# Two chained conditioned attention layers on eight cores: statistics of x taken for each sequence alone, and four other reorderings

## The chip, the cores and the metric

The kernel runs on the 8 cores of one Trainium2 chip. Each core takes 4 of the 32 sequences and all of the weights; the cores exchange nothing. The metric is the device time in microseconds of the slowest core. Times inside a core are counted from its first instruction.

## The reference

Two layers work on x of 32 sequences x 128 positions x 512 features, each with a condition vector of 1024 values per sequence. Cut to what matters:

```
def layer(x, emb, mask, ...):                  # D = 512, H = 16 heads of 32
    xn = layernorm(x) * scale + bias
    q, k, v = xn @ Wq + bq, xn @ Wk + bk, xn @ Wv + bv
    # layer 0: softmax of q over a head's features, of k over positions;
    #          y = q @ (k^T v), head by head  (linear attention)
    # layer 1: y = softmax(q k^T + mask) v, head by head
    film_scale, film_shift = split(silu(emb) @ emb_W + emb_b)
    h = layernorm(y) * (1 + film_scale) + film_shift
    return x + silu(h) @ out_W + out_b
x = layer0(x, cond, mask_int)
x = layer1(x, cond, mask_float)
```

Both layer norms take mean and variance over the 512 features, so each position (one of the 128 partitions) has its own.

## The kernel before, in words

**Units.** A core works in four units: units 0 and 1 are the two pairs of sequences in layer 0, units 2 and 3 the same pairs in layer 1. Within a unit, `s` is the sequence (0 or 1). Every float32 product of a matrix with a weight is split into a rounded upper part and a lower remainder and takes three matmuls (upper x upper, upper x lower weight, lower x upper weight), so that a product of one sequence with a 512 x 512 weight is 8 upper matmuls (`upper_rows`) and 4 lower ones (`lower_rows`).

**Order of work.** There is no scheduler: each engine has a list of steps written out by hand, which it runs strictly in that order, and the engines meet through semaphores (`wait_ge`, `then_inc`). A step that waits holds everything behind it in the list of its engine. PE (TensorE) runs the matmuls and transposes; ACT (ScalarE) rounds upper parts, applies scale and bias, exponentials and tanh; DVE (VectorE) reads products out, takes statistics and maxima and forms lower parts; POOL (GpSimd) takes roots, forms lower parts of weights (`lower`) and masks v; SP (SyncE) issues nearly all DMAs.

**Weights.** 32 pieces of 512 KB (weights and embedding matrices, `raw<-stream`) pass through a ring of four buffers. SP issues piece i when piece i-4 has been used: a weight piece by its `lower`, an embedding piece by its matmuls (`embed(n, k)` takes pieces k and k+1 of layer n). SP's list holds `spread_k(0)` and `spread_q(0)`, the copies of k and q into the wide layouts `k_wide` and `q_wide`, between the last loads of the second layer's embedding: loads to piece 25, `spread_k(0)`, loads 26 to 29, `spread_q(0)`, loads 30 and 31.

**From layer 0 to layer 1 (unit 1 ends, unit 2 begins).** `out_add(0, s)` writes the new x of the first pair (DVE, L1329). `x_stats(2)` takes bn_stats of both sequences (L1145) and then aggregates both (L1149 to L1151). POOL's `root(2)` adds eps (L379), takes the power -0.5 (L381) of both as one 128x2 operand, and forms the shift of each (L385); in POOL's list it stands behind `lower(1, QW, 0)` (L422). ACT's `x_norm(2)` normalises both sequences (L519), then come `k_read(1, 0)` and `k_read(1, 1)` (L548), `q_read(1)` (L553), `x_scale(2)` (L509) and `x_upper(2)` (L531). PE's `turn_x(2)` transposes both (L750), and `k1(0, 0)` (L794) starts when `x_upper(2)` is done. The transposed softmax of q of unit 1 (`turn_q(1)`) goes into PSUM buffer `bank_a`, which the v product of unit 1 and `k1` use too, so that `turn_q(1)` follows `v_rows(1, 1)` and its read, and `k1(0, 0)` waits for `q_read(1)`.

**Within unit 1 and 2.** PE's list around the embedding of layer 1 reads: `q1(0, 0)`, `turn_y(1, 0)`, `turn_y(1, 1)` (L899), `embed(1, 0)`, `embed(1, 2)` (L934), `q1(0, 1)`, `v_rows(2, 0)` (L769, L774), `embed(1, 4)`, `out_rows(1, 0)`, `out_rows(1, 1)` (L913, L918), `embed(1, 6)`, four `rough` products, `turn_embedding(1)`, four more `rough`, `v_rows(2, 1)`, `turn_max(0)` (L990), `turn_x(3)`, then the scores of the first pair (L1002). The `rough` products give the maxima of the softmax (DVE, L1256), two buffers' worth ahead of DVE; `turn_max` needs all eight maxima, `split_shift` (DVE, L1263 and L1265) forms the shift from it, and the first scores wait for that. ACT's and DVE's lists run the tail of unit 1 (z, tanh, u, upper and lower part of u) between the upper and lower parts of k and q of unit 2 (`k_upper`, `q_upper` on ACT, `k_lower`, `q_lower` on DVE, L1242).

**Second pair in layer 1.** `rough(1, n)`, `v_rows_end(3, 1)`, `turn_max(1)`, `out_rows(2, 0)`, then the scores of the second pair.

Of the kernel before, what the change touches and what calls it, by code (L numbers as in the profile page):

```python
# [22 lines left out]
ALU = mybir.AluOpType  # L23
# [53 lines left out]
def pair(u):  # L77
    return u % PAIRS
# [20 lines left out]
def build():  # L99
# [14 lines left out]
    with ExitStack() as ctx:  # L114
# [259 lines left out]
        def _(pool):  # L374
            def root(u):

                need(pool, x_normed, 2 * u)
                pool.wait_ge(moments_done, u + 1)
                nc.gpsimd.tensor_tensor(out=rstd[:], in0=moments[:, :, 1], in1=eps[:], op=ALU.add).then_inc(eps_added, 1)  # L379
                pool.wait_ge(eps_added, u + 1)  # L380
                nc.gpsimd.tensor_tensor(out=rstd[:], in0=rstd[:], in1=power[:], op=ALU.pow).then_inc(rstd_done, 1)  # L381
                if u > 0:
                    pool.wait_ge(rstd_done, u + 1)
                    for s in range(2):
                        nc.gpsimd.tensor_scalar(x_shift[:, s:s + 1], moments[:, s, 0:1], rstd[:, s:s + 1], -1.0,  # L385
                                                ALU.mult, ALU.mult).then_inc(x_shift_done, 1)

# [63 lines left out]
            pool.wait_ge(consts_done, 2)  # L451
            root(0)
            lower(0, VW, 0)
            lower(0, VW, 1)
            root(1)
            k_scale(0, 0)
# [21 lines left out]
            v_mask(0, 0)  # L478
            root(3)
            v_mask(0, 1)  # L480
# [13 lines left out]
        def _(act):  # L494
# [16 lines left out]

            def x_norm(u):

                act.wait_ge(x_shift_done, 2 * u)
# [3 lines left out]
                for s in range(2):  # L518
                    nc.scalar.activation(x_rows[:, :, s], res[:, pair(u), s].rearrange("p (c d) -> p c d", c=C), ACT.Identity,  # L519
                                         scale=rstd[:, s:s + 1], bias=x_shift[:, s:s + 1]).then_inc(x_normed, 1)  # L520

# [132 lines left out]
            clear_wide(q_wide[:, 0, C - 1])  # L654
            x_norm(1)
            q_expose(0, 0)
# [49 lines left out]
            x_norm(3)  # L706
            x_scale(3)
# [29 lines left out]
        def _(pe):  # L737
# [4 lines left out]

            def turn_x(u):

                pe.wait_ge(x_normed, 2 * u + 2)
                if u == 1:
                    pe.wait_ge(q_shifted, 2)
                for c in range(C):
                    for s in range(2):
                        last = nc.tensor.transpose(x_bank(u)[:, c // 2, (c % 2) * PT + s * T:(c % 2) * PT + (s + 1) * T],  # L750
                                                   x_rows[:, c, s], ident[:])
                    if c % 2:
                        last.then_inc(x_turned, 1)
# [112 lines left out]
            def turn_q(p):  # L866
                pe.wait_ge(q_exped, 2 * p + 2)
                pe.wait_ge(v_read, 2 * p + 2)
                for s in range(2):
                    for c in range(C):  # L870
                        last = nc.tensor.transpose(bank_a[:, s, c * T:(c + 1) * T], q_exp[:, s, c * P:(c + 1) * P], ident[:])
                last.then_inc(q_turned, 1)
# [261 lines left out]
        def _(dve):  # L1134
            link = chained(dve, chain)

            def x_stats(u):
                if u < PAIRS:
                    dve.wait_ge(x_in[u], 16)
                else:  # L1140
                    dve.wait_ge(out_read, 2 * (u - PAIRS) + 2)
                for s in range(2):
                    if (u, s) == (0, 1):
                        dve.wait_ge(x_second_in, 16)
                    nc.vector.bn_stats(stats[:, s, :], res[:, pair(u), s, :]).then_inc(stats_done, 1)  # L1145
                dve.wait_ge(stats_done, 2 * u + 2)
                if u > 1:
                    dve.wait_ge(x_shift_done, 2 * (u - 1))
                nc.vector.memset(idle[:], 0.0)  # L1149
                for s in range(2):  # L1150
                    last = nc.vector.bn_aggr(moments[:, s, :], stats[:, s, :])  # L1151
                last.then_inc(moments_done, 1)

            def x_norm(u):
                dve.wait_ge(rstd_done, u + 1)
                for s in range(2):
                    nc.vector.tensor_scalar(x_rows[:, :, s], res[:, pair(u), s].rearrange("p (c d) -> p c d", c=C),
                                            moments[:, s, 0:1], rstd[:, s:s + 1],
# [421 lines left out]
```

## Time and profile before

| what | us |
|---|---|
| time, median of 2 runs | 193.22 (193.02 to 193.42) |
| the profiled execution's own time | 192.04 |
| span of its slowest core (core 5), first to last instruction | 190.5 |
| span of the other cores | 187.4 to 189.0 |
| PE busy on core 5 | 172.9 (91% of the span) |
| DVE, ACT, POOL busy on core 5 | 116.5, 85.2, 66.6 |
| DMA queue of SP, share of 16 engines' time | 45.0% |

The rows below are from core 5 unless they say otherwise. A timeline's row gives start, duration, engine, line, operation, output<-input, count, and in brackets how long the engine was idle before it and what released it. A row of the chain gives start, duration and what the chain that ended last ran through. A row of waits gives who waited for whom, the sum of the waits, how many, and the longest.

### The profile page before, as it was taken

Reading aid. Unit: us, or ns where it says so; the run is one execution under the profiler, and the core shown is the slowest. Engines: PE = TensorE matmul, PEld = TensorE weight load, DVE = VectorE, ACT = ScalarE, POOL = GpSimd, SP = SyncE. Lnnn points to the kernel's source line nnn. Section 1 sums busy time; section 2 is a strip of 40 time slices with the busy share of each in tenths; the row PEclk is TensorE's granted clock in tenths of the full one; section 3 lists DMA queues with packets and bytes.
Section 4 is the critical chain, followed back from the end, with each engine's and each line's share of the span. In section 5 each row is a group of like instructions: output and inputs, shape, how many; then the busy total and the mean of one; then the engine's idle time right before and its main releaser. Section 6 shows DMA issues by size and latency. Waiting matters only on the chain.

```text
span 190.5 us, 3550 instructions; the slowest of 8 cores (187.4 to 190.5 us)
## 1 busy us (share of the span) xinstructions
PE 172.9 (91%) x1096; PEld 140.9 (74%) x1096; DVE 116.5 (61%) x270; ACT 85.2 (45%) x130; POOL 66.6 (35%) x96
## 2 busy tenths in 40 slices
PE   6938999999999996799994999999999998999893
PEld 6937957668987885789591857778999756788671
DVE  5558998465587983478645187903137895124781
ACT  4669937164855543933441013746324500443340
POOL 7300297900689278193602020207542202001100
PEclk9985899999999999999999999999999999999999
DMA  7799868269563503315579992000004280100012
GB/s 121 218 299 328 239 246 255 89 207 276 169 158 109 163 15 110 110 53 169 118 200 249 160 193 80 3 0 0 3 0 110 53 172 0 55 0 3 0 57 110
DMA packets 12476, 23.36 MB, mean 123 GB/s; under 512 B 1189, under 2 KB 7333, under 8 KB 12330
## 3 DMA queue, kind: packets, MB, share of 16 engines
q1 hardware_dynamic: 12168, 23.09, 45.0%
q8 instruction: 9, 0.15, 0.3%
q14 instruction: 9, 0.07, 0.2%
q10 hardware_dynamic: 290, 0.05, 0.1%
HBM read 18.94 MB, written 1.05 MB: 105 GB/s over the span
## 4 chain that ended last, share of the span: by engine, by line
PE 64%; DMA 13%; DVE 8%; issue 5%; ACT 5%; POOL 1%; SPq 1%; DVEq 0%; POOLq 0%; ACTq 0%
DMA raw<-stream 13%; PE bank_a L794 12%; PE bank_b L769 4%; PE bank_y L1027 4%; PE bank_t L934 3%; PE bank_a L1002 3%; PE bank_y L913 3%; PE bank_b L1002 3%; PE bank_b L794 3%; PE bank_b L913 3%; PE bank_t L1027 3%; PE bank_a L769 2%; PE bank_y L899 2%; PE bank_b L774 2%; PE bank_b L918 1%
## 5 line engine op out<-in xcount | busy, mean ns | idle before, releaser
L422 POOL TENSOR_TENSOR w_lo<-raw,w_hi 128x512 fp32r<-128x512 f32 x24 | 30.8, 1310 | 37.7 <-ACT w_hi L502 26.8
L794 PE MATMUL bank_a<-xT_hi,w_hi 128*128 128x256 f32 x64 | 17.3, 308 | 4.6 <-ACT xT_hi L531 4.6
L502 ACT CAST w_hi<-raw 128x1024 fp32r<-128x1024 f32 x16 | 16.3, 1045 | 8.4 <-DMA raw<-stream 5.8
L794 PE MATMUL bank_a<-xT_hi,w_lo 128*128 128x256 f32 x64 | 16.7, 300 | 0.0
L794 PEld LDWEIGHTS bank_a<-xT_hi,w_hi 128*128 128x128 f32 x64 | 12.9, 208 | 4.9 <-issue 4.9
L428 POOL TENSOR_TENSOR v<-v,cols_sb 128x512 f32<-128x512 f32 x4 | 4.5, 1116 | 29.8 <-DVE v L1226 29.8
L794 PEld LDWEIGHTS bank_a<-xT_hi,w_lo 128*128 128x128 f32 x64 | 12.9, 208 | 0.2 <-issue 0.2
L611 ACT ACTIVATE prob<-bank_a,score_off 128x512 f32<-128x512 f32 x8 | 5.5, 688 | 15.1 <-PE bank_a L1006 15.0
L1305 DVE TENSOR_SCALAR yz<-bank_y,film 128x128 f32<-128x128 f32 x28 | 9.6, 407 | 3.5 <-PE bank_y L899 3.3
L794 PE MATMUL bank_a<-xT_lo,w_hi 128*128 128x256 f32 x64 | 10.9, 294 | 0.2
L934 PE MATMUL bank_t<-raw,cond_pad 128*32 128x512 f32 x64 | 8.3, 602 | 2.9 <-DMA raw<-stream 2.7
L408 POOL TENSOR_TENSOR res<-res,wide_rows 128x512 f32<-128x512 f32 x8 | 10.5, 1345 | 0.0
L391 POOL TENSOR_TENSOR y_rstd<-y_moments,eps 128x1 f32<-128x1 f32 x8 | 1.6, 196 | 25.2 <-DVE y_moments L1291 25.2
L1279 DVE RECIPROCAL y_sum<-bank_y 128x16 f32<-128x16 f32 (+1 forms) x5 | 1.2, 237 | 14.6 <-PE bank_y L1027 13.3
L741 PE MATMUL bank_a<-ident 128*128 128x128 f32 x48 | 8.0, 342 | 1.9 <-POOL ident L438 1.9
L769 PE MATMUL bank_a<-w_hi,xT_hi 128*128 128x512 f32 x24 | 9.7, 404 | 0.0
L794 PEld LDWEIGHTS bank_a<-xT_lo,w_hi 128*128 128x128 f32 x64 | 9.2, 200 | 0.6 <-issue 0.6
L769 PE MATMUL bank_a<-w_lo,xT_hi 128*128 128x512 f32 x24 | 9.4, 392 | 0.0
L1242 DVE SCALAR_TENSOR_TENSOR kT<-bank_a,cols_sb,kT 128x256 fp32r<-128x256 f32 x8 | 3.5, 480 | 9.6 <-ACT kT L591 9.6
L741 PEld LDWEIGHTS bank_a<-ident 128*128 128x128 f32 x48 | 7.7, 254 | 1.9 <-issue 1.9
L585 ACT CAST u_hi<-yz 128x512 fp32r<-128x512 f32 (+1 forms) x10 | 5.2, 534 | 8.5 <-DVE yz L1314 8.5
L1027 PE MATMUL bank_y<-v,prob 128*128 128x99 f32 x64 | 8.7, 279 | 0.0
(197 smaller groups left out, 466.2 us busy)
## 6 DMA issues: line engine op xcount, KB each, us to landing
raw<-stream SPq DMA_DIRECT2D x32, 512.0 KB, 5.8
q_wide<-qT SPq DMA_DIRECT2D x8, 256.0 KB, 6.9
wide_rows<-wide SPq DMA_DIRECT2D x1, 1024.0 KB, 13.9
k_wide<-kT SPq DMA_DIRECT2D x8, 128.0 KB, 2.9
out<-res SPq DMA_DIRECT2D x4, 256.0 KB, 2.0
res<-x SPq DMA_DIRECT2D x2, 256.0 KB, 3.0
res<-x SPq DMA_DIRECT2D x1, 512.0 KB, 11.1
cols_sb<-cols ACTq DMA_DIRECT2D x1, 46.0 KB, 8.0
```

The lines of the kernel that those rows point to most:

```text
L408: nc.gpsimd.tensor_tensor(out=res[:, pair(u), s], in0=res[:, pair(u), s], in1=wide[:, n], op=ALU.add).then_inc(res_biased, 1)
L422: nc.gpsimd.tensor_tensor(out=w_lo[:, m, 2 * h + j], in0=raw[:, slot_of(i), j * D:(j + 1) * D], in1=w_hi[:, m, 2 * h + j].bitcast(F32), op ...
L502: nc.scalar.copy(w_hi[:, m, 2 * h:2 * h + 2].rearrange("p c d -> p (c d)"), raw[:, slot_of(i)]).then_inc(w_upper, 1)
L611: nc.scalar.activation(prob[:, n % 4].rearrange("p h t -> p (h t)"), chunk_bank[n % 4], ACT.Exp, bias=score_off[:, k:k + 1]).then_inc(exp_ ...
L741: nc.tensor.matmul(bank_a[:, 1, 0:P], ident[:], ident[:], start=True, stop=True)
L769: nc.tensor.matmul(out, lhs_hi(c, s), w[:, m, c, :], start=(c == 0 and w is w_hi), stop=False)
L794: return nc.tensor.matmul(out, w[:, m, c, f * P:(f + 1) * P], x[:, c].rearrange("p s t -> p (s t)"), start=start, stop=stop)
L913: nc.tensor.matmul(out, u_hi[:, s, c, :], w[:, OW, c, :], start=(c == 0 and w is w_hi), stop=False)
L934: last = nc.tensor.matmul(bank_t[tile * DH:(tile + 1) * DH, 0], cond_pad[:, k + j, :], raw[:, slot_of(pieces[j]), h * D:(h + 1) * D], star ...
L1002: nc.tensor.matmul(bank, kT[:, ks, c, s, :], q_wide[:, qs, c, s].rearrange("p h t -> p (h t)"), start=(k == 0), stop=False)
L1027: last = nc.tensor.matmul(bank[:, c // 2, k * V1:(k + WIDE) * V1], prob[:, n % 4, h, :], v1[:, s, c * HC + h:c * HC + h + WIDE, :].rearran ...
L1305: last = nc.vector.tensor_scalar(z[:, s, c], z_bank(u, s, c), film[:, layer(u), 0, c, n:n + 1], film[:, layer(u), 1, c, n:n + 1], ALU.mult ...
```

## The change

1. The statistics of x, the root, the shift, the normalisation and the transposes are done for one sequence at a time (`x_stats(u, s)`, `root(u, s)`, `x_norm(u, s)` on ACT, `turn_x(u, s)`), each with its own count on the semaphores. DVE's list has `x_stats(2, 0)` between `out_add(0, 0)` and `out_add(0, 1)`, and likewise for unit 3; POOL's `root(2, s)` moves ahead of `lower(1, QW, 0)`.
2. q of unit 1 is transposed into `bank_t`, ahead of `v_rows(1, 1)`; ACT's `q_read(1)` moves between the two normalisations of unit 2, ahead of `k_read`; `k1(0, 0)` waits for the read of v instead.
3. `embed(1, 0)` and `embed(1, 2)` move ahead of `turn_y(1, s)`; `out_rows(1, 0)` moves ahead of `embed(1, 4)`. On ACT `q_upper(0, 1)` and on DVE `q_lower(0, 0)` and `q_lower(0, 1)` move behind steps of the tail of unit 1.
4. `v_rows(2, 1)` keeps only its upper matmuls ahead of `turn_max(0)`; the lower ones follow it.
5. Half of the upper matmuls of `out_rows(2, 0)` (`out_begin`) move ahead of `turn_max(1)`; the rest (`out_end`) follow it.

```diff
+        def q_bank(p):
+            return (bank_a, bank_t)[p]
...
-            def root(u):
-                need(pool, x_normed, 2 * u)
-                pool.wait_ge(moments_done, u + 1)
-                nc.gpsimd.tensor_tensor(out=rstd[:], in0=moments[:, :, 1], in1=eps[:], op=ALU.add).then_inc(eps_added, 1)
-                pool.wait_ge(eps_added, u + 1)
-                nc.gpsimd.tensor_tensor(out=rstd[:], in0=rstd[:], in1=power[:], op=ALU.pow).then_inc(rstd_done, 1)
+            def root(u, s):
+                need(pool, x_normed, 2 * (u - 1) + s + 1)
+                pool.wait_ge(moments_done, 2 * u + s + 1)
+                nc.gpsimd.tensor_tensor(out=rstd[:, s:s + 1], in0=moments[:, s, 1:2], in1=eps[:, 0:1], op=ALU.add).then_inc(eps_added, 1)
+                pool.wait_ge(eps_added, 2 * u + s + 1)
+                nc.gpsimd.tensor_tensor(out=rstd[:, s:s + 1], in0=rstd[:, s:s + 1], in1=power[:, 0:1], op=ALU.pow).then_inc(rstd_done, 1)
...
             k_scale(1, 1)
+            root(2, 0)
+            root(2, 1)
             lower(1, QW, 0)
-            root(2)
             lower(1, QW, 1)
...
             v_mask(0, 0)
-            root(3)
+            root(3, 0)
+            root(3, 1)
             v_mask(0, 1)
...
-            x_norm(2)
+            x_norm(2, 0)
+            q_read(1)
+            x_norm(2, 1)
             k_read(1, 0)
             k_read(1, 1)
-            q_read(1)
             x_scale(2)
...
             q_upper(0, 0)
             tanh(1, 0)
             tanh(1, 1)
-            q_upper(0, 1)
             u_upper(1, 0)
             u_upper(1, 1)
+            q_upper(0, 1)
...
-            def turn_x(u):
-                pe.wait_ge(x_normed, 2 * u + 2)
-                if u == 1:
+            def turn_x(u, s):
+                pe.wait_ge(x_normed, 2 * u + s + 1)
+                if u == 1 and s == 0:
                     pe.wait_ge(q_shifted, 2)
+                if u >= PAIRS and s == 0:
+                    pe.wait_ge(out_read, 2 * (u - PAIRS) + 2)
                 for c in range(C):
-                    for s in range(2):
-                        last = nc.tensor.transpose(...)
-                    if c % 2:
+                    last = nc.tensor.transpose(...)
+                    if s == 1 and c % 2:
                         last.then_inc(x_turned, 1)
...
-                if (u, s) != (UNITS - 1, 1):
+                if layer(u) == 0 or s == 0:
                     v_rows_end(u, s)
...
             def turn_q(p):
                 pe.wait_ge(q_exped, 2 * p + 2)
-                pe.wait_ge(v_read, 2 * p + 2)
+                if p == 0:
+                    pe.wait_ge(v_read, 2)
+                else:
+                    pe.wait_ge(y_read, 2)
...
+            def out_begin(u, s):
+                pe.wait_ge(uhi_done, tail_count(u, s))
+                if pair(u) == 0 and s == 0:
+                    weights_ready(pe, layer(u), OW)
+                for c in range(C // 2):
+                    for w in (w_hi, w_lo):
+                        nc.tensor.matmul(out_bank(u, s), u_hi[:, s, c, :], w[:, OW, c, :], start=(c == 0 and w is w_hi), stop=False)
+
+            def out_end(u, s):
+                for c in range(C // 2, C):
+                    for w in (w_hi, w_lo):
+                        nc.tensor.matmul(out_bank(u, s), u_hi[:, s, c, :], w[:, OW, c, :], start=False, stop=False)
+                pe.wait_ge(ulo_done, tail_count(u, s))
+                for c in range(C):
+                    last = nc.tensor.matmul(out_bank(u, s), u_lo[:, s, c, :], w_hi[:, OW, c, :], start=False, stop=(c == C - 1))
+                last.then_inc(out_done, 1)
...
             def k1(p, h):
                 if p == 0:
-                    pe.wait_ge(qT_done, PAIRS)
+                    pe.wait_ge(v_read, 2 * PAIRS)
...
             out_rows(0, 1)
+            turn_q(1)
             v_rows(1, 1)
             turn_k(1)
-            turn_q(1)
-            turn_x(2)
+            turn_x(2, 0)
+            turn_x(2, 1)
...
             q1(0, 0)
+            embed(1, 0)
+            embed(1, 2)
             turn_y(1, 0)
             turn_y(1, 1)
-            embed(1, 0)
-            embed(1, 2)
             q1(0, 1)
             v_rows(2, 0)
+            out_rows(1, 0)
             embed(1, 4)
-            out_rows(1, 0)
             out_rows(1, 1)
             embed(1, 6)
...
             v_rows(2, 1)
             turn_max(0)
-            turn_x(3)
+            v_rows_end(2, 1)
+            turn_x(3, 0)
+            turn_x(3, 1)
...
             v_rows_end(3, 1)
+            out_begin(2, 0)
             turn_max(1)
-            out_rows(2, 0)
+            out_end(2, 0)
...
-            def x_stats(u):
+            def x_stats(u, s):
...
+                    dve.wait_ge(out_read, 2 * (u - PAIRS) + s + 1)
+                nc.vector.bn_stats(stats[:, s, :], res[:, pair(u), s, :]).then_inc(stats_done, 1)
+                dve.wait_ge(stats_done, 2 * u + s + 1)
+                if u > 1:
+                    dve.wait_ge(x_shift_done, 2 * (u - 2) + s + 1)
+                nc.vector.memset(idle[:], 0.0)
+                nc.vector.bn_aggr(moments[:, s, :], stats[:, s, :]).then_inc(moments_done, 1)
...
             out_add(0, 0)
+            x_stats(2, 0)
             out_add(0, 1)
-            x_stats(2)
+            x_stats(2, 1)
...
             z_form(1, 0)
-            q_lower(0, 0)
             z_form(1, 1)
             u_form(1, 0)
-            q_lower(0, 1)
+            q_lower(0, 0)
             u_form(1, 1)
             u_lower(1, 0)
             u_lower(1, 1)
+            q_lower(0, 1)
...
             out_add(1, 0)
+            x_stats(3, 0)
             out_add(1, 1)
-            x_stats(3)
+            x_stats(3, 1)
```

## Rows read from the trace of the kernel before

**Rows 1.** Spans and granted clock of the cores, two of the eight.

```profile
core 4: 189.0 us, clock 0.980
core 5: 190.5 us, clock 0.982
```

**Rows 2.** Waits of PE on core 5: us in total, times, longest.

```profile
PE bank_a L794 <- ACT xT_hi L531: 4.6, 2, 3.7
PE bank_t L934 <- DMA raw<-stream: 2.7, 2, 2.5
...
PE bank_b L750 <- ACT xt L519: 1.5, 1, 1.5
...
PE bank_b L990 <- DVE shift_q L1256: 0.8, 1, 0.8
...
PE bank_y L899 <- ACT yz L524: 0.2, 1, 0.2
```

**Rows 3.** Waits of PE on core 4.

```profile
PE bank_t L934 <- DMA raw<-stream: 1.5, 2, 0.8
```

**Rows 4.** Chain that ended last, 70 to 82 us: start, us, what.

```profile
70.94 1.30 DVE stats L1145 x2
...
74.27 0.28 POOL x_shift L385
...
75.46 0.80 ACT xt L519
...
77.31 1.00 ACT q_expT L553
...
79.32 0.63 ACT xT_hi L531
...
80.18 1.18 PE bank_a L794 x8
```

**Rows 5.** Timeline of POOL, 66 to 84 us.

```profile
69.81 2.56 POOL L422 TENSOR_TENSOR w_lo<-raw,w_hi 128x512 fp32r<-128x512 f32 x2
```

**Rows 6.** Timeline of all engines, 80 to 90 us: POOL's root of y.

```profile
87.84 0.19 POOL L391 TENSOR_TENSOR y_rstd<-y_moments,eps 128x1 f32<-128x1 f32 x1 [1.66 <-DVE y_moments L1291]
...
88.89 0.26 POOL L398 TENSOR_SCALAR y_shift<-y_moments,y_rstd 128x1 f32<-128x1 f32 x1 [0.17 <-POOL y_rstd L394]
```

**Rows 7.** Chain that ended last, 93 to 104 us.

```profile
93.00 1.04 PE bank_t L934 x8
...
94.53 8.51 DMA raw<-stream
```

**Rows 8.** Timeline of DVE, 91 to 103 us.

```profile
98.96 0.88 DVE L1242 SCALAR_TENSOR_TENSOR qT<-bank_b,cols_sb,qT 128x256 fp32r<-128x256 f32 x2 [2.68 <-ACT qT L591]
```

**Rows 9.** Timeline of SP's DMA issues, 83 to 131 us.

```profile
83.79 2.79 SPq L321 DMA_DIRECT2D raw<-stream  x2
...
94.10 3.53 SPq L321 DMA_DIRECT2D raw<-stream  x4
99.94 4.06 SPq L339 DMA_DIRECT2D q_wide<-qT  x4
```

**Rows 10.** Tiles raw (issue, then landing) and q_wide (landing).

```profile
L321 SPq DMA_DIRECT2D raw<-stream x32: 327/328/4248, 2.0 to 108.7; - x32
...
DMA to landing us min/median/max: 3.1/5.8/12.8
...
DMA to landing us min/median/max: 3.6/6.9/13.8
```

**Rows 11.** Timeline of DVE, 107 to 120 us: the last two of the first eight maxima.

```profile
116.25 1.28 DVE L1256 TENSOR_REDUCE shift_q<-bank_a 128x4 f32<-128x512 f32 x2
```

**Rows 12.** Chain that ended last, 115 to 121 us.

```profile
115.80 1.81 PE bank_t L769 x8
...
119.75 0.94 PE bank_a L1002 x3
```

**Rows 13.** Chain that ended last, 158 to 162 us.

```profile
158.98 2.02 PE bank_y L913 x8
```

More of the change, by code:

```diff
@@ L374, in _ @@
         def _(pool):
[L375 to L381 removed]
+            def root(u, s):
[4 more added lines that the diff above has]
+                nc.gpsimd.tensor_tensor(out=rstd[:, s:s + 1], in0=rstd[:, s:s + 1], in1=power[:, 0:1], op=ALU.pow).then_inc(rstd_done, 1)
                 if u > 0:
[L383 to L386 removed]
+                    pool.wait_ge(rstd_done, 2 * u + s + 1)
+                    nc.gpsimd.tensor_scalar(x_shift[:, s:s + 1], moments[:, s, 0:1], rstd[:, s:s + 1], -1.0,
+                                            ALU.mult, ALU.mult).then_inc(x_shift_done, 1)
             def y_root(u, s):
@@ L451, in _ @@
             pool.wait_ge(consts_done, 2)
-            root(0)
+            root(0, 0)
+            root(0, 1)
             lower(0, VW, 0)
             lower(0, VW, 1)
-            root(1)
+            root(1, 0)
+            root(1, 1)
             k_scale(0, 0)
@@ L510, in x_scale, with x_norm @@
                                          scale=col(base + NS, c), bias=col(base + NB, c)).then_inc(x_scaled_a, 1)
-            def x_norm(u):
-                act.wait_ge(x_shift_done, 2 * u)
+            def x_norm(u, s):
+                act.wait_ge(x_shift_done, 2 * (u - 1) + s + 1)
                 act.wait_ge(xlo_done, 2 * u)
@@ L517, in x_norm @@
                     act.wait_ge(emb_turned, u - 1)
-                for s in range(2):
-                    nc.scalar.activation(x_rows[:, :, s], res[:, pair(u), s].rearrange("p (c d) -> p c d", c=C), ACT.Identity,
-                                         scale=rstd[:, s:s + 1], bias=x_shift[:, s:s + 1]).then_inc(x_normed, 1)
+                nc.scalar.activation(x_rows[:, :, s], res[:, pair(u), s].rearrange("p (c d) -> p c d", c=C), ACT.Identity,
+                                     scale=rstd[:, s:s + 1], bias=x_shift[:, s:s + 1]).then_inc(x_normed, 1)
             def y_norm(u, s):
@@ L654, in _ @@
             clear_wide(q_wide[:, 0, C - 1])
-            x_norm(1)
+            x_norm(1, 0)
+            x_norm(1, 1)
             q_expose(0, 0)
@@ L701, in _ @@
             tanh(1, 1)
-            q_upper(0, 1)
             u_upper(1, 0)
             u_upper(1, 1)
+            q_upper(0, 1)
             copy_embedding(1)
-            x_norm(3)
+            x_norm(3, 0)
+            x_norm(3, 1)
             x_scale(3)
@@ L741, in keep_warm @@
                     nc.tensor.matmul(bank_a[:, 1, 0:P], ident[:], ident[:], start=True, stop=True)
-            def turn_x(u):
-                pe.wait_ge(x_normed, 2 * u + 2)
-                if u == 1:
+            def turn_x(u, s):
+                pe.wait_ge(x_normed, 2 * u + s + 1)
+                if u == 1 and s == 0:
                     pe.wait_ge(q_shifted, 2)
+                if u >= PAIRS and s == 0:
+                    pe.wait_ge(out_read, 2 * (u - PAIRS) + 2)
                 for c in range(C):
-                    for s in range(2):
-                        last = nc.tensor.transpose(x_bank(u)[:, c // 2, (c % 2) * PT + s * T:(c % 2) * PT + (s + 1) * T],
-                                                   x_rows[:, c, s], ident[:])
-                    if c % 2:
+                    last = nc.tensor.transpose(x_bank(u)[:, c // 2, (c % 2) * PT + s * T:(c % 2) * PT + (s + 1) * T],
+                                               x_rows[:, c, s], ident[:])
+                    if s == 1 and c % 2:
                         last.then_inc(x_turned, 1)
@@ L867, in turn_q @@
                 pe.wait_ge(q_exped, 2 * p + 2)
-                pe.wait_ge(v_read, 2 * p + 2)
+                if p == 0:
+                    pe.wait_ge(v_read, 2)
+                else:
+                    pe.wait_ge(y_read, 2)
                 for s in range(2):
                     for c in range(C):
-                        last = nc.tensor.transpose(bank_a[:, s, c * T:(c + 1) * T], q_exp[:, s, c * P:(c + 1) * P], ident[:])
+                        last = nc.tensor.transpose(q_bank(p)[:, s, c * T:(c + 1) * T], q_exp[:, s, c * P:(c + 1) * P], ident[:])
                 last.then_inc(q_turned, 1)
@@ L1034, in _ @@
             keep_warm(WARM_START)
-            turn_x(0)
+            turn_x(0, 0)
+            turn_x(0, 1)
             pe.wait_ge(valid_done, 1)
@@ L1047, in _ @@
             v_rows(0, 1)
-            turn_x(1)
+            turn_x(1, 0)
+            turn_x(1, 1)
             turn_k(0)
@@ L1135, in _, with x_norm @@
             link = chained(dve, chain)
-            def x_stats(u):
+            def x_stats(u, s):
                 if u < PAIRS:
-                    dve.wait_ge(x_in[u], 16)
+                    dve.wait_ge(x_second_in if (u, s) == (0, 1) else x_in[u], 16)
                 else:
-                    dve.wait_ge(out_read, 2 * (u - PAIRS) + 2)
-                for s in range(2):
[L1143 to L1156, printed above, removed]
+                    dve.wait_ge(out_read, 2 * (u - PAIRS) + s + 1)
[5 more added lines that the diff above has]
+                nc.vector.bn_aggr(moments[:, s, :], stats[:, s, :]).then_inc(moments_done, 1)
+            def x_norm(u):
+                for s in range(2):
+                    dve.wait_ge(rstd_done, 2 * u + s + 1)
                     nc.vector.tensor_scalar(x_rows[:, :, s], res[:, pair(u), s].rearrange("p (c d) -> p c d", c=C),
@@ L1402, in _ @@
             nc.vector.memset(pick_off[64:97].bitcast(F32), 1.0).then_inc(picks_cleared, 1)
-            x_stats(0)
+            x_stats(0, 0)
+            x_stats(0, 1)
             dve.wait_ge(mask_cols_in, 16)
@@ L1421, in _ @@
             masks()
-            x_stats(1)
+            x_stats(1, 0)
+            x_stats(1, 1)
             k_shift(0, 1)
```

2 lines of the change are left out of this document (1 added, 1 removed).

## Prediction

> **What bounds the kernel now.** I read the spans of the cores first: core 5 takes 190.5 us, the next one, core 4, 189.0 [rows 1], so the slowest core stands alone by 1.5. The profiled execution took 192.04, which is 1.54 more than its span; the median shown is 193.22, another 1.2 above. I work on the profiled execution and subtract the fall from the median.
>
> Then the page: PE is busy for 91% of the span and carries most of the chain, so time is won only where PE waits or where it repeats less work. No matmul is removed here. The list of PE's waits therefore gives the most that can be won [rows 2]: the wait of 3.7 at the start (for rounded x, behind the first weights) is not touched by the change; what is left is 0.9 of the same entry and 1.5 for ACT's normalised x, both between unit 1 and unit 2, 2.5 for a weight piece at `embed(1, 4)`, and 0.8 at `turn_max(1)`. The change has an edit at each of these places, and one more ahead of the first scores. On core 4 the waits for pieces are 1.5 in two, none over 0.8 [rows 3]: the 2.5 is core 5's own.
>
> **The change part by part.**
>
> *Unit 0 and 1, statistics.* Each unit gets one more add and power on POOL and one more wait on DVE. In unit 0 the transposed x is ready long before ACT has rounded the first weights, and PE waits 3.7 for that [rows 2]; this covers it, and without the cover it would cost the 0.3 to 0.8 that a second root takes. In unit 1 PE never waits for `turn_x` (ACT xt has one wait in the list, that of unit 2). Cost 0.
>
> *From unit 1 to unit 2.* The chain of before [rows 4] runs: statistics of both from 70.94 to 72.24, POOL's root and shifts to 74.55, two normalisations to 76.26, two reads of k, `q_read` for 1.00, scaling, `x_upper` to 79.95, `k1` at 80.18. After the change:
>
> - The first sequence's statistics start before `out_add(0, 1)`, which still had to wait for PE. Its root takes 1.31 on POOL, by the same three instructions on one column for y (87.84 to 89.15) [rows 6]; it ends about when the second's moments are there.
> - The second root also takes about 1.31. DVE ends the second's moments some 0.15 later than before (one more wait), POOL's narrower root and single shift give back about 0.4: the second shift stands at 74.3 instead of 74.55. I take 0.2 earlier (bounds: 0.3 later to 0.5 earlier).
> - While this runs, ACT does the first normalisation and `q_read(1)`, 0.80 + 1.00; from about 72.6 they end at 74.4, when the second shift arrives. So only one normalisation, 0.80, stands behind the last shift instead of two. It ends at about 75.3 instead of 76.26: 0.9 won.
> - `q_read` no longer stands between `k_read` and `x_scale`: 1.00 won. It can move because q now goes into `bank_t`, which was last read by y of unit 0 long before. PE's work stays the same: the eight transposes change places with `v_rows(1, 1)`, whose read by DVE comes 1.0 later and is waited for by nobody until `v_times_k(1, 1)`.
>
> Together 1.9; less 0.1 for small waits I take 1.8 (bounds 0.9, if `q_read` still delays the second normalisation by its length, and 2.3, PE's two waits there, 1.5 and 0.9, nearly whole).
>
> What pays for it is queued on POOL: `lower(1, QW, 0)` ran from 69.81 with its pair of 2.56 [rows 5]; behind the two roots it starts at 74.4, 4.6 later, and the second half 2.6 later. Pieces 22 and 23 are issued that much later, by 77 and 80. `lower(1, VW, 0)` waits for ACT's rounding, which moves up with `x_upper`, so pieces 24 and 25, issued from 83.79 to 86.6 [rows 9], come some 1.5 earlier: the last issue at 84.9.
>
> *The embedding of layer 1.* In the old clock less 1.8: PE used to run `turn_y(1, 0)`, wait 0.2 for `turn_y(1, 1)` [rows 2], then do the embeds from 93.00 [rows 7]. Now the embeds go first, some 1.5 ahead in that clock, so from 89.7, with pieces 24 and 25 due at 84.9 + 5.8, the median landing [rows 10], which is 90.7, as `embed(1, 2)` starts. The 0.2 goes. Pieces 26 and 27, whose issue waited for the first embed until 94.10 [rows 9], go 3.3 earlier, at about 90.8, right behind the copies into `k_wide`.
>
> Then `out_rows(1, 0)` takes the place of `embed(1, 4)`. Before, that embed waited 2.5 for piece 27, which took 8.51 from its issue [rows 7]. Twelve matmuls, about 2.7 (eight in 1.81 [rows 12], four half of it), now lie in that gap. Are they ready? Before, u of unit 1 was late because DVE had `q_lower(0, 1)` ahead of it and sat idle 2.68 for ACT's `q_upper(0, 1)` [rows 8]. In the new lists this stands behind `u_lower(1, 1)`; z starts 1.9 later than before in that clock, but the 2.68 and the 0.88 behind it are out of the way, so that the upper part of u is there a microsecond or more before PE asks and the lower part about half a microsecond before its matmuls. So all of the 2.5 goes; if u were late, 0.5 would come back.
>
> *Ahead of the first scores.* DVE used to take both bn_stats (1.30) after the last `out_add`; now one. The maxima start and end 0.65 earlier, relative to `out_rows(1, 1)`: before, the last ended at 117.53 [rows 11]. `turn_max(0)` stands behind eight instead of twelve matmuls, and the four lower ones (0.9) and `turn_x(3)` (0.9) run while DVE splits the shift, 0.66. The scores, at 119.75 before [rows 12], start at 117.53 - 0.65 + 0.15 + 0.27 + 1.8 = 119.1 in that clock: 0.6 won (bounds 0 and 0.9).
>
> *Second pair.* PE waits 0.8 for the maxima before `turn_max(1)` [rows 2]. Four of the eight upper matmuls of `out_rows(2, 0)`, half of 2.02 [rows 13], go there. Their u and weights are ready long before. Won 0.8; the last 0.2 delays `turn_max` a little, which costs nothing since `out_end` covers the split.
>
> *Sum.* Core 5: 1.8 + 0.2 + 2.5 + 0.6 + 0.8 = 5.9, to 184.6. Core 4 has the same without the 2.5, with some 0.7 instead [rows 3]: 4.1, to 184.9, and is then the slowest. The slowest span falls from 190.5 to 184.9, by 5.6: 193.22 - 5.6 = 187.6.
>
> **The rivals.**
>
> *The DMA queue does not move up.* Pieces 26 to 29 and the copies into `q_wide` share SP's queue behind the copies into `k_wide`; four issues that cost 0.33 each when nothing holds them [rows 10] took 3.53 [rows 9], so the queue was full. If they land only 1.8 earlier, with `k_wide`, then `embed(1, 6)`, which PE now asks for 4.5 earlier (1.8 + 0.2 + 2.5), finds piece 29 up to 2.7 late. The `q_wide` copies go out at the same time as before, about 99.9, since `q_lower(0, 1)` moved back in the list as much as the clock moved up; their longest landing was 13.8 [rows 10], from a last issue near 103, so 116 to 117, where the scores are now due at 119.75 - 5.1 = 114.6. Either costs about 1.6 (they overlap): 189.2. Against it: before, the copies ran against pieces 27 to 29; now these are ahead of them.
> The Trainium skill, DMA: Bandwidth & Descriptors, section Queues, rings and completion order, has each DMA engine consume the descriptors of one queue in ring order, so an earlier issue would not overtake `k_wide`. By that rule alone this rival's 189.2 would be the time; the four issues of 3.53 agree with a queue that fills, but the row does not show where the landing is set.
>
> *The measured runs had no such stall.* The 2.5 is one core's in one execution. If the slowest core of the measured runs owed its time to something else, only 1.8 + 0.2 + 0.6 + 0.8 = 3.4 falls: 189.8. For it: core 4; against it: core 5, which sets the profiled time, has it.
>
> *Slower: the embeds stall in front of `turn_y`.* Before, the transposes stood ahead of the embeds and went on while pieces were late; now everything in PE's list stands behind piece 25. It is issued at about 84.9; with the longest landing of any piece, 12.8 [rows 10], it comes at 97.7 instead of 90.7 and PE loses 7.0: 187.6 + 7.0 = 194.6. It decides from 11.4 after the issue on (5.6 lost), against a median of 5.8. Against it: PE's list has no long wait there now, with the same pieces issued 1.5 later [rows 2].
>
> *The split does not do what it says:* if ACT gets the second shift 1 later (POOL busy at the roots beside DVE's statistics), the transition wins 0.8 instead of 1.8: 188.6, inside the forecast's own range.
>
> **How the numbers follow.** Forecast 187.6, chance 0.63, own range 186.5 to 189.1 (the bounds of the transition, -0.5 and +0.9, and of the scores, -0.3 and +0.6; below that 0.3 if core 5's whole 5.9 counts). DMA queue 0.16 (189.2), no stall 0.15 (189.8), slower 0.04 (194.6); 0.02 elsewhere. The range 186.3 to 189.9 (0.2 is what the two runs lie off their median) leaves out the slower case and part of each other's edges. A measurement of this kernel tells about 2% from no change, that is below 189.36 or above 197.1: faster takes the forecast and most of the DMA rival, 0.76; within 2%, the rest of it, the no-stall case and most of the slower one, 0.22; slower by over 2%, 0.02.
>
> **What would show it.** After: no wait of PE for ACT's xt over 0.6 at `turn_x(2)`; `k1(0, 0)` at about 78.4 on a core like core 5; `embed(1, 4)` behind `out_rows(1, 0)` with no wait for a piece; the first scores at about 114.6; no wait at `turn_max(1)`; all core spans within 1.5 of each other below 185.5. A wait of PE at `embed(1, 2)` or `embed(1, 6)` for a piece, or of the first scores for `q_wide`, would show the rivals. A second shift later than 74.6 would prove the transition wrong.

## The result, and the profile after

The changed kernel takes 189.56 us (median of 11 runs) where the kernel before takes 192.36 on the same chip: ratio 0.9875, 95% interval 0.983 to 0.9921. On the 193.22 of the prediction that is a fall of 2.4 us, where 5.6 were forecast. The profiled execution took 189.88, with a slowest span of 188.3. The ratios compare the means of undisturbed executions, so they need not be the quotient of the medians beside them; in all four runs of one experiment below, e2_qw_after_x, six or all of the eight cores held a lower clock (means of 0.87 to 0.90), so its time is not compared and only its stages are read.

Spans and granted clock of TensorE (1.00 is the 2.4 GHz level, 0.50 the 1.2 GHz one) of the cores after, three of the eight:

```profile
core 4: 188.3 us, clock 0.973
core 5: 186.9 us, clock 0.973
...
core 7: 185.5 us, clock 0.972
```

Beside [rows 1], core 5 has lost 3.6, and core 4, now the slowest, only 0.7. Core 5 reached unit 1's k product at 45.89 in this execution and at 46.00 before, so it can be followed start by start, against the prediction's clock too. Its waits of PE after (us in total, times, longest):

```profile
PE bank_a L804 <- ACT xT_hi L537: 3.0, 1, 3.0
PE bank_a L804 <- DVE xT_lo L1211: 2.5, 2, 2.2
...
PE bank_b L760 <- ACT xt L525: 0.5, 1, 0.5
```

Of [rows 2] the wait of 2.5 for a piece, the one for the maxima at `turn_max(1)`, the one for ACT's yz, the second one for ACT's `xT_hi` (0.9) and two thirds of the one for ACT's xt are gone. A new one has come: 2.2 for DVE's `xT_lo`. The timeline of PE on core 5 after, the instructions at which stages begin:

```profile
45.89 0.36 PE L804 MATMUL bank_a<-xT_hi,w_hi 128*128 128x256 f32 x1
...
78.37 0.36 PE L804 MATMUL bank_a<-xT_hi,w_hi 128*128 128x256 f32 x1 [0.26 <-DVE xT_hi L1206]
...
81.73 0.71 PE L804 MATMUL bank_a<-xT_lo,w_hi 128*128 128x256 f32 x4 [2.18 <-DVE xT_lo L1211]
...
84.19 2.08 PE L904 MATMUL bank_y<-attn,q_expT 128*128 128x132 f32 x8
86.06 1.29 PE L904 MATMUL bank_t<-attn,q_expT 128*128 128x132 f32 x8
87.10 0.36 PE L804 MATMUL bank_a<-xT_hi,w_hi 128*128 128x256 f32 x1
...
117.23 0.95 PE L1034 MATMUL bank_a<-q_wide,kT 128*128 128x512 f32 x3
...
158.14 0.85 PE L1034 MATMUL bank_a<-q_wide,kT 128*128 128x512 f32 x3
```

`k1(0, 0)` starts at 78.37, where the prediction had 78.4. Its second matmul group then waits 2.18, and `k1(0, 1)` starts 8.73 after `k1(0, 0)`. In the trace of before these two starts are 80.18 [rows 4] and 85.70, 5.52 apart:

```profile
83.91 1.14 PE L891 MATMUL bank_y<-attn,q_expT 128*128 128x132 f32 x8 [0.28 <-DVE attn L1235]
84.88 1.06 PE L891 MATMUL bank_t<-attn,q_expT 128*128 128x132 f32 x8
85.70 0.36 PE L794 MATMUL bank_a<-xT_hi,w_hi 128*128 128x256 f32 x1
```

DVE on core 5 in this stretch, first before, then after (start, us):

```profile
77.58 1.00 DVE L1166 TENSOR_SCALAR xt<-bank_b,cols_sb 128x256 f32<-128x256 f32 x2 [3.93 <-PE bank_b L750]
78.68 0.43 DVE L1173 CAST xT_hi<-xt 128x512 fp32r<-128x512 f32 x1
80.04 0.69 DVE L1175 TENSOR_TENSOR xT_lo<-xt,xT_hi 128x512 fp32r<-128x512 f32 x1 [0.93 <-ACT xT_hi L531]
80.64 0.68 DVE L1178 TENSOR_TENSOR xT_lo<-xt,xT_hi 128x512 fp32r<-128x512 f32 x1
81.25 2.41 DVE L1235 COPY attn<-bank_y 32x128 f32<-32x128 f32 x8
```

```profile
76.15 0.99 DVE L1199 TENSOR_SCALAR xt<-bank_b,cols_sb 128x256 f32<-128x256 f32 x2 [1.71 <-PE bank_b L760]
77.25 0.98 DVE L1206 CAST xT_hi<-xt 128x512 fp32r<-128x512 f32 x1
78.14 1.78 DVE L1208 TENSOR_TENSOR xT_lo<-xt,xT_hi 128x512 fp32r<-128x512 f32 x1
79.84 1.75 DVE L1211 TENSOR_TENSOR xT_lo<-xt,xT_hi 128x512 fp32r<-128x512 f32 x1
81.51 2.40 DVE L1268 COPY attn<-bank_y 32x128 f32<-32x128 f32 x8
```

The same instructions of the same shape take 0.98, 1.78 and 1.75 instead of 0.43, 0.69 and 0.68: 2.71 longer in three. Those that read PSUM (the scaling from `bank_b`, the copies from `bank_y`) keep their time. What is different beside them is POOL. Before, between two stretches of `lower` instructions (lowers, for short), POOL did nothing from 77.00 to 81.03:

```profile
74.50 2.50 POOL L422 TENSOR_TENSOR w_lo<-raw,w_hi 128x512 fp32r<-128x512 f32 x2
81.03 5.15 POOL L422 TENSOR_TENSOR w_lo<-raw,w_hi 128x512 fp32r<-128x512 f32 x4 [4.04 <-ACT w_hi L502]
```

After, the two displaced halves of `lower(1, QW, ...)`, two instructions each, fill that gap, and POOL runs eight lowers without a pause from 74.20 on:

```profile
73.98 0.26 POOL L388 TENSOR_SCALAR x_shift<-moments,rstd 128x1 f32<-128x1 f32 x1 [0.17 <-POOL rstd L385]
74.20 11.00 POOL L425 TENSOR_TENSOR w_lo<-raw,w_hi 128x512 fp32r<-128x512 f32 x8
```

Seen one by one, five of these eight take 1.27 to 1.29, about as long as the two before (2.50 in all). The other three, those that start at 77.89, 79.33 and 81.00, take 1.48, 1.71 and 1.73; in each of them one of DVE's three parts of x ends. So both engines stretch while both work on operands in SBUF. The three parts of x end at 78.23, 79.92 and 81.59, each 0.3 to 0.6 after a lower ends (77.94, 79.37, 81.04).

By the Trainium skill, SBUF — State Buffer, section SBUF: two separate sides, VectorE and GpSimd share one pair of ports; an instruction of VectorE with two inputs in SBUF (or in a mode that uses two ports) or one of GpSimd holds it as a lock to its end, and the other engine stands still meanwhile. The trace agrees for DVE: the 1.09 that the first `xT_lo` takes longer is under the 1.27 of one lower, and DVE ends just behind POOL each time. For POOL it agrees in part: the three lowers lose 1.1 together, less than the 1.8 that DVE's three parts take alone.

The wait has a second price. Stretches of core 5 (us, busy time of PE, PEld, DVE, ACT, POOL, then PEclk, the granted clock, DMA share, GB/s), before and after:

```profile
82.00:84.00 2.00, 1.72 (x15) 1.54 (x14) 1.57 (x6) 0.28 (x1) 2.00 (x3) 1.00 0.00 0
84.00:86.00 2.00, 2.00 (x18) 2.00 (x19) 1.23 (x4) 0.56 (x2) 2.00 (x2) 1.00 0.51 158
```

```profile
82.00:84.00 2.00, 2.00 (x16) 2.00 (x15) 1.82 (x7) 0.00 (x0) 2.00 (x3) 0.77 0.18 59
84.00:86.00 2.00, 2.00 (x10) 1.96 (x10) 0.56 (x2) 0.84 (x2) 1.20 (x1) 0.50 0.73 252
```

Behind the wait the granted clock falls to 0.50, the 1.2 GHz level: the eight products into `bank_y` that took 1.14 before (83.91) now take 2.08 (84.19). All eight cores of after show this fall, none of before in that stretch.

Start to start on core 5, in us, one execution of each kernel (e2 apart, whose later stages ran at another clock). The columns run from unit 1's k product to `k1(0, 0)`, from there to `k1(0, 1)`, to the first scores, to the second pair's scores, and to the last matmul:

| kernel | to k1(0,0) | to k1(0,1) | to first scores | to second scores | to the end |
|---|---|---|---|---|---|
| before | 34.2 | 5.5 | 34.1 | 42.0 | 25.2 |
| after | 32.5 | 8.7 | 30.1 | 40.9 | 25.2 |
| e1 | 33.3 | 5.5 | 30.1 | 40.9 | 25.2 |
| e3 | 32.5 | 7.6 | 30.1 | 40.9 | 25.2 |
| e5 | 34.2 | 6.7 | 32.4 | 42.0 | 25.1 |
| e6 | 33.0 | 5.5 | 30.1 | 40.9 | 25.2 |
| e7 | 33.3 | 5.5 | 30.1 | 40.9 | 25.2 |
| e8 | 33.3 | 5.5 | 30.5 | 42.0 | 25.2 |
| e9 | 33.0 | 5.5 | 30.1 | 40.4 | 25.4 |

After less before, from unrounded starts: -1.7, +3.2, -3.9, -1.1, 0, in sum -3.5; the other 0.1 of core 5's fall lies ahead of unit 1's k product. The other cores agree within 0.4 in each column of after; of before only the third column differs between cores, from 31.5 to 34.1, with the waits for pieces. So each place that the change aims at gives about what was forecast or more, and one place that it doesn't aim at takes 3.2 back.

### The profile page after: what moved, and what is told of

The parts are those of the page before. It is cut to its first block, busy times and chain, and to the rows that moved or that the text cites. A ratio compares the mean times of both kernels' runs of the same rounds, so it can differ in the third digit from the quotient of the medians.

```text
span 188.3 us, 3600 instructions; the slowest of 8 cores (185.5 to 188.3 us)
## 1 busy us (share of the span) xinstructions
PE 172.9 (92%) x1096; PEld 142.3 (76%) x1096; DVE 120.6 (64%) x274; ACT 85.3 (45%) x130; POOL 70.2 (37%) x104
## 4 chain that ended last, share of the span: by engine, by line
PE 69%; DVE 9%; DMA 9%; issue 6%; ACT 3%; SPq 1%; POOL 1%; DVEq 0%; POOLq 0%; ACTq 0%
PE bank_a L804 14%; DMA raw<-stream 9%; PE bank_b L804 6%; PE bank_b L779 4%; PE bank_y L1059 4%; PE bank_t L966 4%; PE bank_b L1034 3%; PE bank_a L1034 3%; PE bank_t L1059 3%; PE bank_y L912 2%; PE bank_a L779 2%; PE bank_y L945 2%; PE bank_b L784 2%; DVE xT_lo L1211 1%; PE bank_y L904 1%
## 5 line engine op out<-in xcount | busy, mean ns | idle before, releaser
L425 POOL TENSOR_TENSOR w_lo<-raw,w_hi 128x512 fp32r<-128x512 f32 x24 | 31.8, 1355 | 34.4 <-ACT w_hi L509 23.2
L804 PE MATMUL bank_a<-xT_hi,w_hi 128*128 128x256 f32 x64 | 18.0, 314 | 4.1 <-ACT xT_hi L537 3.8
L804 PE MATMUL bank_a<-xT_hi,w_lo 128*128 128x256 f32 x64 | 17.9, 315 | 0.0
L804 PEld LDWEIGHTS bank_a<-xT_hi,w_hi 128*128 128x128 f32 x64 | 13.5, 215 | 4.4 <-issue 4.4
L804 PE MATMUL bank_a<-xT_lo,w_hi 128*128 128x256 f32 x64 | 11.8, 312 | 2.8 <-DVE xT_lo L1211 2.8
L804 PEld LDWEIGHTS bank_a<-xT_hi,w_lo 128*128 128x128 f32 x64 | 13.9, 222 | 0.2 <-issue 0.2
L804 PEld LDWEIGHTS bank_a<-xT_lo,w_hi 128*128 128x128 f32 x64 | 10.0, 217 | 3.1 <-issue 3.1
L750 PE MATMUL bank_a<-ident 128*128 128x128 f32 x48 | 7.4, 324 | 1.9 <-POOL ident L441 1.9
L585 ACT ACTIVATE z_tanh<-yz 128x512 f32<-128x512 f32 (+1 forms) x10 | 5.4, 545 | 7.4 <-DVE yz L1338 7.3
```

The source lines that it names most:

```text
L425: nc.gpsimd.tensor_tensor(out=w_lo[:, m, 2 * h + j], in0=raw[:, slot_of(i), j * D:(j + 1) * D], in1=w_hi[:, m, 2 * h + j].bitcast(F32), op ...
L585: nc.scalar.activation(z_tanh[:, s, at], z[:, s, at], ACT.Tanh).then_inc(tanh_done, 1)
L750: nc.tensor.matmul(bank_a[:, 1, 0:P], ident[:], ident[:], start=True, stop=True)
L804: return nc.tensor.matmul(out, w[:, m, c, f * P:(f + 1) * P], x[:, c].rearrange("p s t -> p (s t)"), start=start, stop=stop)
```

## The experiments

The theory, P in the quoted texts: the two halves of `lower(1, QW, ...)`, pushed behind the roots, run on POOL beside DVE's parts of x and make them slow; PE waits, and the clock falls after the wait. Its rivals: the lost time belongs to the statistics, the roots or the moved `q_read` themselves; or the fall of the clock alone is the loss. All ratios are against the kernel before on the same chip.

**e1_qw0_first**: the change, with one POOL step put back.

```diff
+            lower(1, QW, 0)
             root(2, 0)
             root(2, 1)
-            lower(1, QW, 0)
             lower(1, QW, 1)
```

> The changed kernel with one part undone: POOL's lower(1, QW, 0) stands ahead of the two roots of unit 2 again, lower(1, QW, 1) behind them. Theory P (POOL's lower of a weight beside DVE's x_parts(2) makes DVE's instructions on two SBUF operands slow, PE waits for xT_lo, and the wait lets TensorE's clock fall): lower(1, QW, 1) now ends near 77.5, before xT_lo; both xT_lo instructions take 0.69 instead of 1.78 and 1.75, PE waits under 0.5 for them, the clock stays at its upper level between 75 and 95, and from the first to the second half of k1 it is 5.5 instead of 8.6. The transition starts k1 some 0.5 to 1.2 later than the changed kernel. Time about 187.2, ratio to before 0.975. Rival Q (x_parts is late and the clock falls because of the new order on ACT and PE, POOL has no part in it): the slow instructions and the fall of the clock remain, time 190 or more, ratio 0.988 to 0.993.

Measured: 186.17 against 190.47, ratio 0.9767 (0.9715 to 0.982), 2.1 us better than the change by the ratios. DVE, then POOL, on core 5:

```profile
76.84 0.43 DVE L1206 CAST xT_hi<-xt 128x512 fp32r<-128x512 f32 x1
77.73 0.69 DVE L1208 TENSOR_TENSOR xT_lo<-xt,xT_hi 128x512 fp32r<-128x512 f32 x1 [0.47 <-ACT xT_hi L537]
78.34 0.69 DVE L1211 TENSOR_TENSOR xT_lo<-xt,xT_hi 128x512 fp32r<-128x512 f32 x1
```

```profile
68.41 2.53 POOL L425 TENSOR_TENSOR w_lo<-raw,w_hi 128x512 fp32r<-128x512 f32 x2
...
73.46 2.49 POOL L425 TENSOR_TENSOR w_lo<-raw,w_hi 128x512 fp32r<-128x512 f32 x2
78.72 5.15 POOL L425 TENSOR_TENSOR w_lo<-raw,w_hi 128x512 fp32r<-128x512 f32 x4 [2.77 <-ACT w_hi L509]
```

The lower in front of the roots holds them up, which costs 0.8 of the transition (33.3 instead of 32.5). But POOL is free from 75.95 to 78.72, while DVE splits x (but for the last 0.3); the durations of before are back, the stage is 5.5 again on all eight cores and the clock doesn't fall there. Statistics, roots and `q_read` are as in the change, only later, so they aren't the cause.

**e3_busy_wait**: the change, with PE kept at work through the wait. This adds ten products of `ident`, the identity matrix, with itself into a free bank (20 instructions in the trace).

```diff
+                if first_of == 2:
+                    pe.wait_ge(qT_done, PAIRS)
+                    for _ in range(10):
+                        nc.tensor.matmul(bank_t[:, 1, 0:P], ident[:], ident[:], start=True, stop=True)
```

> The changed kernel with ten products of the identity with itself, into a part of bank_t that nobody reads, between the upper and the lower matmuls of the first block of k1, where PE waits for xT_lo: it adds work and takes none away. This tells the clock's share from the wait's. Theory P: xT_lo still takes 1.78 and 1.75; PE is busy in the wait, the clock does not fall between 75 and 95, and first to second half of k1 is 7.5 instead of 8.6; time about 188.5, ratio 0.982. Rival Q (the clock's fall is the answer to something before k1): it falls all the same, 8.6 or more, time 189.6 or more.

Measured: 187.17, ratio 0.9817 (0.9766 to 0.9868). PE on core 5, then two of its stretches of 2 us on core 0 as in the tables above:

```profile
78.48 2.39 PE L823 MATMUL bank_t<-ident 128*128 128x128 f32 x20
80.83 0.71 PE L804 MATMUL bank_a<-xT_lo,w_hi 128*128 128x256 f32 x4
```

```profile
82.00:84.00 2.00, 1.70 (x16) 1.53 (x14) 1.63 (x6) 0.23 (x1) 2.00 (x3) 1.00 0.28 49
84.00:86.00 2.00, 2.00 (x18) 2.00 (x19) 1.18 (x4) 0.60 (x2) 1.00 (x1) 1.00 0.55 221
```

DVE is as slow as in the change (`xT_lo` 1.77 and 1.75), yet the clock stays at 1.00 on all cores and the stage is 7.6. So of the 3.2 lost on core 5, about 1.1 is the clock after the wait and 2.1 (7.6 less 5.5) the wait itself. The rival that the clock alone is the loss falls.

**e5_before_qw1_late**: the kernel before, with the second half of `lower(1, QW, ...)` alone held back until DVE has scaled x.

```diff
             root(2)
+            pool.wait_ge(x_scaled_v, 6)
             lower(1, QW, 1)
```

> The kernel before with one wait added: POOL's lower(1, QW, 1) waits until DVE has scaled x of unit 2, so that it runs beside x_parts(2); nothing else differs. Theory P: of DVE's x_parts(2) at least one instruction of 0.43 or 0.69 takes more than 1.0, PE waits 0.7 to 2 for xT_lo, first to second half of k1 6.2 to 8.5 instead of 5.5, with or without a fall of the clock; time 0.5 to 3 above before, ratio 1.003 to 1.015. Rival Q: DVE's instructions keep 0.43 and 0.69, 5.5 stays, ratio 0.997 to 1.003.

Measured: 192.89, ratio 1.0119 (1.0046 to 1.0192). The halves of `lower(1, VW, ...)` follow directly, so POOL runs six lowers from 77.81 on. DVE on core 5:

```profile
77.70 0.43 DVE L1174 CAST xT_hi<-xt 128x512 fp32r<-128x512 f32 x1
79.07 0.73 DVE L1176 TENSOR_TENSOR xT_lo<-xt,xT_hi 128x512 fp32r<-128x512 f32 x1 [0.94 <-ACT xT_hi L532]
79.73 1.77 DVE L1179 TENSOR_TENSOR xT_lo<-xt,xT_hi 128x512 fp32r<-128x512 f32 x1
```

Nothing of the change is in this kernel, and the second `xT_lo` is stretched as after the change; the two parts ahead of it keep 0.43 and 0.73. PE waits 1.2 for it on all eight cores, and the stage is 6.6 to 6.7 on six. On the other two, 1 and 4, the clock falls behind this shorter wait and it is 7.5 to 7.6.

**e2_qw_after_x**: the change, with both halves held back until DVE has split x.

```diff
+            pool.wait_ge(xlo_done, 6)
             lower(1, QW, 0)
             lower(1, QW, 1)
```

> The changed kernel with POOL held quiet while DVE runs x_parts(2): lower(1, QW, 0) waits for both xT_lo of unit 2; every other list is that of the changed kernel, and k1 starts at the same place. Theory P: xT_hi 0.43 and xT_lo 0.69 each, no clock fall, first to second half of k1 5.5 instead of 8.6. The four lowers come some 4.5 later, so pieces 24 and 25 too, and embed(1, 2), now ahead of turn_y, waits up to 3 for them: time 187 to 190, ratio 0.972 to 0.988. Rival Q: 8.6 as in the changed kernel, and the late pieces on top: 191 to 193.

Measured: 203.11 (202.92 to 203.6), far off what I expected. In the disputed stage the theory holds (5.5 on all cores). But all later lowers, and the pieces loaded into the buffers that they free, come later, and PE waits for a piece at `embed(1, 2)`. PE's waits and two stretches of core 7:

```profile
PE bank_t L967 <- DMA raw<-stream: 5.1, 1, 5.1
```

```profile
95.00:100.00 5.00, 4.37 (x20) 2.74 (x21) 1.28 (x4) 0.00 (x0) 0.00 (x0) 0.50 0.84 239
...
140.00:180.00 40.00, 39.97 (x239) 34.41 (x237) 19.60 (x41) 10.07 (x19) 7.16 (x9) 0.81 0.21 47
```

From 100 us on, all cores of this execution show a granted clock of 0.81 to 0.83, which was not looked into; how much of the time is the late pieces and how much this clock stays open. That the lowers cannot be late without price is shown by the 5.1.

**e6_qread_first**: e1, with `q_read` ahead of both normalisations, since in e1 the first shift comes late.

```diff
+            q_read(1)
             x_norm(2, 0)
-            q_read(1)
             x_norm(2, 1)
```

> The kernel of e1 with one more move on ACT: q_read(1) ahead of both normalisations of unit 2. In e1 the first shift came with POOL's root behind lower(1, QW, 0), so that q_read ended after the second shift and held the second normalisation. Theory P with the chain of the transition: the second normalisation starts 0.3 to 0.5 earlier, k1 too, the rest unchanged; time 185.8, ratio 0.974. If something other than ACT holds k1, no change: 0.977.

Measured: 186.51 against 191.24, ratio 0.9735 (0.9684 to 0.9786). `k1(0, 0)` comes 0.3 to 0.4 earlier than in e1; the ratios' intervals overlap.

**e7_embed_first**: e1, with `embed(1, 4)` put back ahead of `out_rows(1, 0)`. It asks whether that order or the earlier issue of the pieces took away the wait of 2.5 [rows 2].

```diff
+            embed(1, 4)
             out_rows(1, 0)
-            embed(1, 4)
```

> The kernel of e1 with embed(1, 4) ahead of out_rows(1, 0) again, as before the change; the pair of embeds stays ahead of turn_y. This asks which of the two moves took away the wait for pieces 26 and 27. Theory A (the matmuls of out_rows must lie in the gap): waits of 0.5 to 2.5 at embed(1, 4) come back on most cores, time 0.5 to 2 above e1, ratio 0.980 to 0.988. Rival B (the earlier issue of the pieces alone is enough): no wait, ratio 0.975 to 0.979.

Measured: 187.18, ratio 0.9773 (0.9725 to 0.9822). PE's waits on core 2, from 88 us on:

```profile
PE bank_t L966 <- DMA raw<-stream: 1.0, 1, 1.0
```

That is the longest; cores 0 and 5 have none. The third column goes from 30.1 to 31.2 over the cores, where before it went from 31.5 to 34.1. So in these executions the earlier pieces take most of the wait away and the order covers the rest, up to 1.1.

**e8_late_maxima**: e1, with the maxima's two edits undone (`v_rows_end(2, 1)` ahead of `turn_max(0)`, `out_begin(2, 0)` behind `turn_max(1)`).

```diff
+            v_rows_end(2, 1)
             turn_max(0)
-            v_rows_end(2, 1)
...
-            out_begin(2, 0)
             turn_max(1)
+            out_begin(2, 0)
```

> The kernel of e1 with two parts undone: the lower matmuls of v_rows(2, 1) stand ahead of turn_max(0) again, and all of out_rows(2, 0) behind turn_max(1). Prices read from the stages of the two kernels: from embed(1, 6) to the first scores 9.3 to 9.9 instead of 9.0 (the single bn_stats stays), from turn_max(1)'s start to the second scores 3.0 instead of 2.0, with 0.0 to 0.1 given back before it. Time 1.0 to 1.6 above e1, ratio 0.983. If these matmuls only fill time in which PE would have waited elsewhere: less than 0.4 above e1.

Measured: 187.87, ratio 0.9808 (0.9742 to 0.9874). The first scores come 0.4 later and the second 1.1, and the wait of [rows 2] is back on core 5:

```profile
PE bank_b L1022 <- DVE shift_q L1289: 0.8, 1, 0.8
```

Of the 0.9 won ahead of the first scores, the order of the four matmuls is thus 0.4; the other 0.5 is left for the shorter statistics on DVE, which were not undone by themselves. The 1.1 of the second pair is all `out_begin`.

**e9_mask_late**: e6, and POOL kept away from DVE's two-operand work in another place. In e1, `v_mask(1, 0)` on POOL (1.35) runs beside DVE's `u_lower`, which takes 2.13 for its two; here POOL waits for that.

```diff
+            pool.wait_ge(ulo_done, tail_count(UNITS - 2, 1))
             v_mask(1, 0)
```

> The kernel of e6 with one wait added on POOL: the masking of v for the third sequence waits until DVE has formed the lower parts of u of unit 2. In the kernel before, the changed one and e1, one of the two u_lower(2, s) took about 1.45 instead of 0.69 while POOL masked v, and the maxima of the second pair started behind it. Theory P: both u_lower take 0.69, the maxima start 0.6 to 0.8 earlier and PE's two short waits there (0.45 together) go: time 0.3 to 0.5 below e6, ratio 0.972. If POOL's masking has no part in it: u_lower stays at 1.45, no change from e6.

DVE on core 5, e1 and then e9:

```profile
145.39 2.13 DVE L1356 TENSOR_TENSOR u_lo<-yz,u_hi 128x512 fp32r<-128x512 f32 x2
147.45 1.28 DVE L1289 TENSOR_REDUCE shift_q<-bank_b 128x4 f32<-128x512 f32 x2
```

```profile
145.45 0.68 DVE L1357 TENSOR_TENSOR u_lo<-yz,u_hi 128x512 fp32r<-128x512 f32 x1
146.34 0.69 DVE L1357 TENSOR_TENSOR u_lo<-yz,u_hi 128x512 fp32r<-128x512 f32 x1 [0.21 <-ACT u_hi L592]
146.95 1.28 DVE L1290 TENSOR_REDUCE shift_q<-bank_b 128x4 f32<-128x512 f32 x2
```

Measured: 185.68 (185.36 to 186.1), ratio 0.9695 (0.9648 to 0.9742), the best of all, and faster than both kernels. The maxima start at 146.95 instead of 147.45, 0.5 earlier (0.6 to 0.8 were expected), though this execution had reached unit 1's k product 0.4 later; by the table 0.5 is won before the second scores and 0.2 lost behind them. Against e6 the gain is small: five of e6's six runs lie above all six of this kernel, the sixth beside its fastest, and the intervals of the ratios overlap.

## Why the prediction was wrong

The step that failed is the one under "What pays for it is queued on POOL". It had the displacement right (`lower(1, QW, 0)` starting at 74.4; on core 5 it starts at 74.20) and priced it by the later issue of pieces 22 and 23 alone. It put nothing in the sum for what runs on DVE in the place to which the lowers move, the three parts of x (77.25 to 81.59 on core 5). Before, POOL was idle there for 4.04; that gap was what let DVE split x at full speed. The price was 2.9 to 3.2 over the cores, 2.1 of core 5's 3.2 by the wait and 1.1 by the clock. 5.6 less 3.1 is 2.5, and 2.4 was measured, but that match is in part luck: on core 4 the other places gave 5.1 where 4.1 were forecast, and in the profiled execution this core came to unit 1's k product 1.2 later than before. The rival in which POOL and DVE get in each other's way put this at the roots and the statistics, at 1.0, and there it did not happen.

The other steps:

- *From unit 1 to unit 2*: predicted 1.8, measured 1.7. The second shift stands at 73.98 + 0.26 = 74.24, predicted 74.3; PE waits 0.5 for ACT's xt; `k1(0, 0)` starts 0.03 off. The bound of 0.9, with `q_read` in the way, did not come.
- *Embedding of layer 1*: 2.5 for the piece and 0.2 for y predicted. In layer 1 no core waits for a piece any more. Before, core 0 waited 2.2 there, so the wait was not core 5's own, as the prediction had it. Pieces 26 to 29 are issued from 94.20 on core 5; less the 3.2 lost before, that is 91.0, where 90.8 was predicted. With the first scores' term the third column gives 3.9 on core 5 where 3.3 were forecast, and 1.5 on core 6, which had no wait for a piece, where 0.8 were. e7 shows that the twelve matmuls of cover were needed for 1.1 at most.
- *First scores*: 0.6 predicted, 0.9 by the time from `embed(1, 6)` to the scores, 9.9 before and 9.0 after; it was the upper bound. That leaves 0.5 to 0.6 in place of the 0.2 for y; what the rest is was not taken apart.
- *Second pair*: 0.8 predicted, 1.1 measured; e8 gives the same from the other side.
- *All spans within 1.5 below 185.5*: they go from 185.5 to 188.3. Besides the lost 3.1, core 4 reached unit 1's k product 1.5 later than core 5 in this execution, a spread that e1 and before have as well.
- *The rivals*: no wait for a piece in layer 1 is left, so the DMA rival and the slower one did not come; the no-stall case lands near the measured time, for another reason.

With the one step mended, the change is worth 0.9767 (e1) to 0.9735 (e6), 4.5 to 5.1 of the 5.6.

## What to carry to other kernels

When a step is moved on POOL, look at what DVE does in the place where it lands: two instructions that both work from SBUF can stretch each other (here 0.69 became 1.78 on DVE and 1.27 became 1.73 on POOL), and an idle gap on POOL may be what keeps DVE on time. A wait of PE that is new can be priced too low by its own length, because the clock behind it may fall as well (2.1 and another 1.1 here). Putting one line of a list back (e1) showed the loss here.

## What had not been expected of the hardware

- A wait of 2.2 in the middle of dense work was followed by a stretch at the 1.2 GHz level on all eight cores; in e5 a wait of 1.2, on all eight cores, was followed by one on two of them. Twenty small matmuls put into the wait (e3) kept the clock at 1.00.
- In e2 the granted clock read 0.81 to 0.83 in the stretches from 100 us on, neither 0.50 nor 1.00, in an execution whose cores had waited up to 5.1 for pieces. No run here tells whether the one follows from the other.
